# Third buffers for the rows, biases and outputs of two expert mixtures, and gamma and beta sent one tile ahead

### What is the reference?

```python
# block 0: router softmax, the top 2 of 8 experts, F = 352
h = gelu(xt @ w1[e]) * (xt @ v1[e]);  out = sum_k weight_k * (h @ w2[e]) + bias
# block 1: the top 2 of 8 experts, weights normed to sum 1, F = 512
h = gelu(xf @ Wi_e + bi_e) * sigmoid(xf @ Wg_e + bg_e)
r = xf + (h @ Wo_e + bo_e)
y = (r - mean(r)) * rsqrt(var(r) + 1e-12) * g_e + b_e      # g_e is gamma, b_e is beta
```

### What was edited?

Buffers: a third one for the rows `xg`, for `bo_row`, for the outputs `ysb`, for gamma and beta (`vecs`), for the copies `ids_now` and `wnow`, and a third and fourth for `ebcol`. The semaphores `xg_in`, `vec_in` and `y_stored` become three each (by i % 3), and the first and the last of them are shared by both mixtures. The waits that protect a buffer look one tile further back (`stored_until`, `rows_weighted`). The other buffers stay.

Order on SP: refill(i) issues the rows and `bo` of tile i+3 (before: i+2) under the same waits, then the down weights of tile i+1, then gamma and beta of tile i+1 (before: of tile i, and behind the up weights), then the up weights of tile i+3 with `ebcol` of tile i+3 behind them on the same semaphore (before: `ebcol` of tile i+1 behind the down weights). The experts' numbers are read once at the head of refill, two value loads, where each load had read its own. Rows and `bo` of tile 2 go out ahead of the loop, before the up weights of tile 2. TensorE's wait for the up weights now also covers `ebcol`, and ScalarE waits for that semaphore in place of the one of the down weights.

```diff
-                def load_x(i, r, e=None):
+                    if L == 1:
+                        sp.dma_start(ebcol[:, i % 4, :],
+                                     ebias[:, bass.ds(e, 1), :].rearrange("p a n -> p (a n)")).then_inc(up_in[i % 3], 16)
+
+                def load_x(i, e=None):
...
                 for i in range(2):
-                    load_x(i, i)
-
+                    load_x(i)
                 sp.wait_ge(gT_mm[L], 1)
+                load_x(2, expert_of(2))
                 load_up(2)
 
                 def refill(i, r):
 
-                    if i + 2 < TILES:
-                        e2 = expert_of(i + 2)
+                    e1 = expert_of(i + 1) if i >= 1 else None
+                    e3 = expert_of(i + 3) if i + 3 < TILES else None
+                    if i + 3 < TILES:
                         sp.wait_ge(gT_mm[L], i + 1)
                         sp.wait_ge(ids_set[L], i + 1)
                         if L == 1:
                             sp.wait_ge(xb_set, i + 1)
-                        load_x(i + 2, r, e2)
+                        load_x(i + 3, e3)
                     if i >= 1:
-                        e1 = expert_of(i + 1)
                         sp.wait_ge(down_mm[L], i * nch)
                         load_down(i + 1, 1 - r, e1)
+                    if L == 1 and i >= 1:
+                        if i >= 2:
+                            sp.wait_ge(y_set[1], i - 1)
+                        load_vecs(i + 1, e1)
                     if i + 3 < TILES:
-                        e3 = expert_of(i + 3)
                         sp.wait_ge(up_mm[L], (i + 1) * nch)
                         load_up(i + 3, e3)
-                    if L == 1 and i >= 2:
-
-                        sp.wait_ge(y_set[1], i - 1)
-                        load_vecs(i, r)
...
-                        if L == 1 and f == 0:
-                            act.wait_ge(dn_in[L][r], (k + 1) * 16 * NDN[L])
+                            act.wait_ge(up_in[i % 3], third_of(L, i, 16, 32))
...
                     dve.wait_ge(ids_set[1], i + 1)
-                    if not (isinstance(i, int) and i < 2):
-                        dve.wait_ge(rows_weighted, rows_until(i - 1))
+                    if i >= 3:
+                        dve.wait_ge(rows_weighted, rows_until(i - 2))
...
-                    if not (isinstance(i, int) and i < 2):
-                        dve.wait_ge(y_stored[L][r], stored_until(i))
+                    if i >= 3:
+                        dve.wait_ge(y_stored[i % 3], stored_until(L, i))
```

More of the change, by code:

```diff
@@ L177, in build @@
         ids = sb("ids", [P, TILES, 4], U32)
-        ids_now = sb("ids_now", [P, 2, 4], U32)
+        ids_now = sb("ids_now", [P, 3, 4], U32)
         wrow = sb("wrow", [P, 2, 4])
-        wnow = sb("wnow", [P, 2, 4])
-        ebcol = sb("ebcol", [P, 2, 8])
+        wnow = sb("wnow", [P, 3, 4])
+        ebcol = sb("ebcol", [P, 4, 8])
         estats = sb("estats", [P, 4, 6])
@@ L254, in build @@
         hT_more = take(H_BUFS - 2, TILE)
+        xg_third = take(4, DX)
+        bo_third = take(D)
+        ysb_third = take(4, D)
+        vecs_third = take(2, D)
         wu_third = take_r(2, 2 * F1)
@@ L283, in build @@
         up_in = [sem(f"up_in{r}") for r in range(3)]
-        xg_in = [[sem(f"xg_in{L}{r}") for r in range(2)] for L in range(2)]
+        xg_in = [sem(f"xg_in{r}") for r in range(3)]
         dn_in = [[sem(f"dn_in{L}{r}") for r in range(2)] for L in range(2)]
-        vec_in = [sem(f"vec_in{r}") for r in range(2)]
+        vec_in = [sem(f"vec_in{r}") for r in range(3)]
         raw_in = [sem(f"raw_in{r}") for r in range(2)]
@@ L297, in build @@
         shift_set = sem("shift_set")
-        y_stored = [[sem(f"y_stored{L}{r}") for r in range(2)] for L in range(2)]
+        y_stored = [sem(f"y_stored{r}") for r in range(3)]
         gathered = [sem(f"gathered{n}") for n in range(4)]
@@ L346, in hidden, with vecs_of, rows_out, rows_in @@
             return hT[:, h, :] if h < 2 else hT_more[:, h - 2, :]
+        def vecs_of(i):
+            return vecs[:, i % 3, :, :] if i % 3 < 2 else vecs_third
+        def rows_out(i):
+            return ysb[:, i % 3, :, :] if i % 3 < 2 else ysb_third
+        def rows_in(i):
+            return xg[:, i % 3, :, :] if i % 3 < 2 else xg_third
+        def bias_in(i):
+            return bo_row[:, i % 3, :] if i % 3 < 2 else bo_third
+        def third_of(L, i, first, second):
+            return len(range(i % 3, TILES, 3)) * first + (i // 3 + 1) * second if L else (i // 3 + 1) * first
         def first_row(i):
@@ L445, in build @@
         PIECES = len(PIECE) // 2
-        NDN = [2, 2]
+        NDN = [2, 1]
         block = ctx.enter_context(nc.Block())
@@ L1517, in first_outputs @@
             def first_outputs(L):
-                for r in range(2):
-                    act.wait_ge(y_stored[L][r], all_stored(r))
+                for r in range(3):
+                    act.wait_ge(y_stored[r], (L + 1) * all_stored(r))
                 for b in range(4):
@@ L1844, in residual @@
                     dve.wait_ge(ids_set[1], i + 1)
-                    if not (isinstance(i, int) and i < 2):
-                        dve.wait_ge(rows_weighted, rows_until(i - 1))
+                    if i >= 3:
+                        dve.wait_ge(rows_weighted, rows_until(i - 2))
                     K, W = ROWS[i], ROWS[i] * P
-                    dve.tensor_copy(wnow[:, r, 0:K], wrow[:, r, 0:K])
+                    dve.tensor_copy(wnow[:, i % 3, 0:K], wrow[:, r, 0:K])
                     dve.wait_ge(down_mm[L], (i + 1) * nch)
@@ L1888, in normalize @@
                     dve.wait_ge(xhat_set, i + 1)
[L1889 to L1890 removed]
+                    if i >= 3:
+                        dve.wait_ge(y_stored[i % 3], stored_until(L, i))
                     for q in range(ROWS[i]):
[L1892 removed]
+                        ins = dve.scalar_tensor_tensor(rows_out(i)[:, q, :], y[:, q, :], everstd[:, r, q:q + 1], vecs_of(i)[:, 1, :],
                                                        ALU.mult, ALU.add)
```

73 lines of the change are left out of this document (32 added, 41 removed).

### What did one profiled run look like?

How to read it: one execution, slowest core, us unless ns; L and a number is a source line. 1 busy time by engine, 2 the same in 40 slices (tenths; PEclk the granted TensorE clock), 3 DMA queues, 4 the chain that set the end, 5 groups by cost and what they waited for, 6 DMA issues and landing times. The chain is left out here.

```text
span 1027.8 us, 17792 instructions
## 1 busy us (share of the span) xinstructions
PE 914.6 (89%) x5382; PEld 589.7 (57%) x5384; DVE 813.6 (79%) x1855; ACT 600.9 (58%) x1242; POOL 582.6 (57%) x638
## 2 busy tenths in 40 slices
PE   5779999999999999989999955889996999999760
PEld 4643343444434344448888854656654888889760
DVE  7675999998999999615555548699995799999775
ACT  6214788888888888863333326323332777777552
POOL 7322378886654753004555636358785287887760
PEclk9996999999999999999999985689998999999995
DMA  6824365655545543035656754023412477767838
GB/s 200 309 80 148 116 210 155 208 164 171 193 126 177 157 162 111 5 128 178 204 192 195 226 154 122 21 82 112 127 58 85 156 222 221 202 221 211 242 117 249
DMA packets 120209, 164.80 MB, mean 160 GB/s; under 512 B 18321, under 2 KB 81906, under 8 KB 117042
## 3 DMA queue, kind: packets, MB, share of 16 engines
q1 hardware_dynamic: 94290, 109.08, 35.4%
q0 software_dynamic: 17376, 50.38, 14.2%
q10 hardware_dynamic: 8448, 4.20, 1.4%
HBM read 103.92 MB, written 60.06 MB: 160 GB/s over the span
## 5 line engine op out<-in xcount | busy, mean ns | idle before, releaser
L1783 DVE TENSOR_REDUCE nmax<-ps 128x1 f32<-128x512 f32 x512 | 323.2, 681 | 44.7 <-PE ps L1110 43.4
L1388 ACT ACTIVATE stage<-ps 128x512 f32<-128x512 f32 x512 | 274.7, 594 | 58.3 <-PE ps L1104 52.0
L923 POOL DMA_INDIRECT token_y<-stage,ids_now x156 | 167.7, 1075 | 108.8 <-DVE stage L1838 50.5
L1110 PE MATMUL ps<-stage,stage 32*128 32x512 f32 x512 | 187.3, 517 | 9.2 <-DVE nmax L1783 9.2
L864 POOL DMA_INDIRECT slots_x<-xn,pos x128 | 153.7, 1201 | 37.6 <-issue 36.5
L1104 PE MATMUL ps<-stage,stage 32*128 32x512 f32 x512 | 169.0, 488 | 4.2 <-ACT stage L1388 1.8
L1104 PEld LDWEIGHTS ps<-stage,stage 32*128 32x128 f32 x512 | 68.1, 185 | 153.8 <-ACT stage L1388 122.2
L1215 PE MATMUL ps<-stage,stage 128*32 128x512 f32 x1024 | 140.7, 622 | 0.0
L1262 PE MATMUL ps<-stage,stage 128*128 128x128 f32 (+1 forms) x1092 | 131.9, 277 | 1.2 <-DVE stage L1908 1.0
L1262 PEld LDWEIGHTS ps<-stage,stage 128*128 128x128 f32 (+1 forms) x1092 | 127.5, 194 | 1.8 <-DVE stage L1908 1.4
L367 PE MATMUL ps<-stage,stage 128*128 128x512 f32 (+1 forms) x322 | 122.0, 379 | 4.0 <-ACT stage L1436 3.1
(11 more groups left out here) (252 smaller groups left out, 1524.8 us busy)
## 6 DMA issues: line engine op xcount, KB each, us to landing
stage<-halves_w SPq DMA_DIRECT2D x23, 1024.0 KB, 5.0
stage<-halves_w SPq DMA_DIRECT2D x23, 704.0 KB, 4.7
stage<-slots_x SPq DMA_DIRECT2D x32, 260.0 KB, 4.2
stage<-q_halves SPq DMA_DIRECT2D x32, 256.0 KB
halves_w<-stage POOLq DMA_DIRECT2D x16, 512.0 KB
k_halves<-stage SPq DMA_DIRECT2D x24, 256.0 KB
q_halves<-stage SPq DMA_DIRECT2D x24, 256.0 KB
stage<-k_halves SPq DMA_DIRECT2D x128, 48.0 KB
```

Source lines behind the costliest of these rows:

```text
L923: pool.indirect_dma_start(out=token_y, out_offset=bass.IndirectOffsetOnAxis(ap=ids_now[:, r, q:q + 1], axis=0), in_=ysb[:, r, q, :], in_of ...
L1110: pe.matmul(ps[:, (0, 1, 7)[bank_of(v, i)], :], head_rows(Qs, g2, j2)[:, t * P:(t + 1) * P], head_rows(Ks, g2, j2), start=True, stop=True) ...
L1388: act.activation(probs[:, t % 2, j, :], ps[:, 2 + bank_of(u, i), :], ACT.Exp, scale=SCALE).then_inc(exp_set, 1)
L1783: dve.tensor_reduce(nmax[:, g % 2, at:at + 1], ps[:, (0, 1, 7)[bank_of(v, i)], :], AX, ALU.max, negate=True).then_inc(max_set, 1)
```

### What were the times without the change?

| what | us |
|---|---|
| median of 3 runs | 1024.97 |
| lowest, highest | 1020.64, 1033.06 |
| the profiled execution | 1029.58 |
| its span | 1027.8 |
| busy: TensorE matmul | 914.6 |
| busy: VectorE | 813.6 |
| busy: ScalarE | 600.9 |
| busy: GpSimd | 582.6 |

### What happened to the run time?

The edit saved 0.64% of the run time.

| | runs | median us | lowest to highest |
|---|---|---|---|
| before | 20 | 1021.81 | 1018.95 to 1035.88 |
| after | 20 | 1017.7 | 1013.34 to 1024.11 |

The ratio after/before is 0.9936, with a 95% interval of 0.9912 to 0.9959: 6.5 us less, between 4.2 and 9.0. Forecast were 8.8 us less. The medians lie only 4.1 us apart and the means 7.3, because 8 of the 20 executions of before took 1028 us or more and none of after did; no run shows why. In a later comparison of 12 runs against 35 the ratio was 0.9952 (0.9909 to 0.9994).

A forecast was written before the change was run, and what follows sets the result against it. Late rows and output bias stall TensorE in the small tiles; then POOL paces them. 6.3 us (second mixture) plus 2.5 (first) make 8.8 off a median of 1024.97: 1016.2 us, range 1009 to 1025.

The forecast's parts named there:

- First mixture, 2.5 us forecast: First mixture: TensorE's three waits for rows, 2.7 us in sum, go; 2.5 us taken, between 1.5 and 2.7.
- Second mixture, 6.3 us forecast: Second mixture's small tiles: TensorE 7.1 us ahead, POOL at most 6.8, so 6.3 us won.
- The five waits for `bo` go: Second mixture, TensorE: rows and bias one tile earlier remove five waits for the output bias, 7.1 us.
- POOL allows no more than 6.8 us: Second mixture: POOL reaches tile 18's add no sooner; its waits from there to tile 22's add, 6.8 us, cap the gain.
- What is late next: Tiles 17 to 19: POOL's root delays VectorE's normalization, that ScalarE's weighting, that TensorE; tile 20's turn at 965.4, not 970.10.
- I take no loss: Second mixture's small tiles: transfers, near their limit, cost nothing, up to 3 us as the other end; down weights the tightest.
- The new place of gamma and beta ... Cost 0: Second mixture, SP: gamma and beta ahead of the up weights cost 0, as a later wait covers theirs.
- The clock: Second mixture: down projections behind the 1.93 us wait lost 1.39 us to a lower clock, counted as winnable seen from TensorE.
- E: Rival: new waits at tiles 17 to 21 keep the granted clock down; 1027 us with two slow tiles, 1032 with three; chance 0.07.
- A: Main case: POOL and its root pace the small tiles, 1016.2 us, own range 1013 to 1019; chance 0.48.
- C: Rival: down weights or gamma and beta come late, transfers take part back; gain 4.8 us, 1020.2; chance 0.21.
- POOL's 4.9 us: Second mixture's small tiles: POOL's own pace per tile without its waits, 4.9 us, under TensorE's 5.35.

The follow-up runs named there:

- e_x2: Changed kernel, but in the second mixture rows and output bias of tile i+2, not i+3, are sent in refill(i): mixtures 148.5 and 214.3 us.
- c_after: The changed kernel profiled once more, no edit: mixtures 148.7 and 207.5 us.

### Why was the prediction right, and where it was not?

The time: 6.5 us less (4.2 to 9.0) against 8.8; 1017.7 us against 1016.2, inside the range. That these two stand only 1.5 us apart is in part luck. The forecast started from the median of three executions, 1024.97, which lies 3.2 us over the median of twenty; the same 8.8 us off 1021.81 would have been 1013.0. And the two terms missed in opposite ways.

**First mixture, 2.5 us forecast, 3.4 measured.** The mechanism was right: no wait for rows is left. The term was read too small, because I added the wait rows. The starts of TensorE's turns of tiles 19 to 22 in the kernel before:

```profile
583.60 0.44 PE L1233 MATMUL ps<-ident,stage 128*128 128x128 f32 x2 [1.33 <-DMA stage<-slots_x]
587.55 0.44 PE L1233 MATMUL ps<-ident,stage 128*128 128x128 f32 x2
592.41 0.44 PE L1233 MATMUL ps<-ident,stage 128*128 128x128 f32 x2 [0.97 <-DMA stage<-slots_x]
596.71 0.44 PE L1233 MATMUL ps<-ident,stage 128*128 128x128 f32 x2 [0.39 <-DMA stage<-slots_x]
```

and of tiles 19 to 21 in the kernel after:

```profile
575.29 0.38 PE L1253 MATMUL ps<-ident,stage 128*128 128x128 f32 x2
...
578.98 0.38 PE L1253 MATMUL ps<-ident,stage 128*128 128x128 f32 x2
...
582.67 0.38 PE L1253 MATMUL ps<-ident,stage 128*128 128x128 f32 x2
```

A tile takes 3.69 us where nothing is late. Before, the periods that end with these turns were 5.18 (from 578.42), 3.95, 4.86 and 4.30: 1.49, 0.26, 1.17 and 0.61 over it, 3.53 in sum, of which the wait rows show 1.33, nothing, 0.97 and 0.39, 2.69 in sum. About 0.2 us of each wait lies under the modelled end of the matmul before it, and one whole wait lies there. The period was the number to take. The kernel before had none that was free of a wait, but its matmuls would have given it: behind the turn at 583.60 the last one starts at 587.21, the next could follow 0.12 us later, and that is 3.73 us.

**Second mixture, 6.3 us forecast, 3.3 measured.** By steps:

- The five waits for `bo` go: right. Undone, they come back (11.0 us in seven).
- POOL allows no more than 6.8 us, and reaches the add of tile 18 no sooner: right. 172.8 us from the start against 172.9, then 5.1, 5.0 and 5.2 us a tile against the 5.0 that I took.
- What is late next: right, link by link. TensorE waited for ScalarE and ScalarE for VectorE in tiles 17 to 19, and VectorE for the root in the last two of them. I had put tile 20's turn 4.7 us earlier than before, and it came 4.6 us earlier (174.0 us from the start against 178.6). The extra work on POOL confirms the chain; the two runs that were to loosen it did not, each for another reason.
- "I take no loss" for the transfers: this step failed. The sum of the bytes is not where: 5.9 us a tile at full share (1.8 MB at 300 GB/s are 6.0) against 5.35 of TensorE would be a loss in any order, and with gamma and beta last the same bytes cost no wait. What I got wrong was who has the lead. I gave the up weights two tiles, and named the down weights as the tightest. The up weights are the only 1 MB, and they go out last in the refill, behind the rows that wait for POOL's late add, behind down weights, and now behind gamma and beta. Those of tile 21 went out at 957.77 and were needed by 966.5, 8.8 us and not two tiles (12.6), and they let TensorE begin at 968.55.
- "The new place of gamma and beta ... Cost 0": this failed, and it is the larger part. I priced the wait ahead of them and not what they do to the load behind them. With 128 KB ahead of them the up weights of tile 21 took 9.7 to 10.5 us to land, with 16 KB 7.0 and with the order turned 8.4 to 8.7, and only the first makes TensorE wait. With that the late up weights are 2.0 to 3.0 us of waits, and 2.1 to 3.0 us reach the end (61.3 to 62.2 us from the turn of tile 16 against 59.2).
- The clock: named for E and as 1.39 us of what there was to win. Behind the 2.00 us wait the granted clock stood at 0.75 for the next tile, and its down projections took 3.58 - 1.95 = 1.63 us more. But that is one execution: in the two other profiles of the same kernel the clock stayed at 1.00 behind waits of 1.25 to 1.76 us. So the 1.4 us that I counted as won with the wait are no firm term, neither before nor after.

So what happened is A up to tile 20, and C behind it, through another load than C named. A alone is the kernel with gamma and beta last: 5.6 to 6.2 us won in the second mixture, against 6.3.

What stays open: whether the first mixture's 3.4 us has a part that is SP's (its value loads are fewer there as well), since no run kept them; and how the time of e_x2 over before, 3.7 us, splits between gamma and beta ahead of the up weights and ebcol's new place, since that kernel with gamma and beta last was not run. Open too is what makes gamma and beta slow to clear, their bytes, their 256 short rows or that all of them read the same two rows; a run with the same bytes in fewer, longer rows would tell.

### What carries over to other kernels?

A prefetch that adds no bytes still costs whatever stands behind it in its queue: order the issues by when the data is needed, the largest and first needed ahead. Price a moved load neither by its issue (1 us here) nor by its bytes at the full rate (0.4 us), but by what it adds to the landing of the load behind it, and read that from the landings. The stretch to look in is one where nobody waits: here the end of the big tiles had the whole effect, 5 us against 8, with TensorE not held up by it. Read what a stage would take without stalls from the spacing of its own repeating instruction, not from the sum of its waits. And before you free one engine, take the pace of the next one from the stretch in which it doesn't wait; that number, POOL's 4.9 us, was within 0.3 of the 5.0 to 5.2 that came.

### What did the runs show of the hardware that I had not expected?

- An issue on SP's queue, 0.33 to 0.38 us in the median, took 0.65 to 1.22 us in four issues in a row (960.24 to 964.05) where the loads ahead had piled up. SP is held up there, and what it would have issued next goes out later.
- Two loads of 64 KB, each 128 copies of a 512 B row, put ahead of 1 MB in the same queue add 2.2 to 3.4 us to its landing (from 5.1 us to between 7.3 and 8.5, tile 18), and for 2 us of that time (936 to 938, kernel after) the transfer engines are busy at 0.24 to 0.34 only.
- 1 MB of up weights that landed in about 5 us took over 10 us from issue to use (957.77 to 968.55, and 967.99 to 978.85), with a transfer share of 0.37 in 2.5 us of the first. A share under 1 is no sign that a queue has room.
- The clock did not follow the length of a wait. It stood under 1.00 behind waits of 1.93 (before), 2.00 (after), 2.32 (more work on POOL), 2.68 (rows not sent earlier, 953.65) and 2.94 us (root earlier), and at 1.00 behind one of 1.76 (c_after) and behind two of 2.28 and 2.77 us (rows not sent earlier again, 945.64 and 969.10).
